# A graph network on one core: gather banks swapped, small steps and transposes re-laid, one transfer per stage buffer

### What is the reference?

```python
# layers, for each of 8 graphs: adj (2048, 2048), x (2048, 128)
deg = jnp.sum(adj, axis=-1)
dinv = jnp.power(deg + 1e-6, -0.5)
a = dinv[:, None] * adj * dinv[None, :]
h = relu((a @ x) @ W1 + b1) + x
h = relu((a @ h) @ W2 + b2) + h
x = (a @ h) @ W3 + b3 + h
# attention
h = x @ W_w.T + W_b
e = (h @ A) @ h.T
e = e + e.T
att = jax.nn.softmax(jnp.where(adj > 0, e, -9e15), axis=0)   # axis 1 of the batch
hp = relu((att * adj) @ h)
coeff = concat([x, hp], -1) @ gate_w + gate_b
out = coeff * x + (1 - coeff) * hp
```

### Which lines change?

The roles of the two PSUM halves are exchanged for the layers: the layers gather in `ps_e` (`bank`), and the weights' products, the projection `h` and the end's row transposes use `ps_z`; the transposes of x and `ut` use `ps_e`. The first unit of the next graph's layers so waits for the last masking of the scores and not for the ReLU out of `ps_z`. The ReLUs all go to ScalarE, some units later (except after the last graph). The last tile's product with the adjacency is made by VectorE alone in the two halves of columns that the gather reads, and GpSimd leaves it out. The first split of the next graph moves into the last attention tiles. Degree sum, root and Newton steps move ahead of the attention, into the end of the third layer, and so do the first two masks, between the splits of `ht` and `ut`. Four of the turns move from the last attention tile into the first layer, which has twelve in place of eight. A stage buffer is filled by one transfer in place of four, with eight neighbouring rows on a partition, so the turn writes with a stride of eight elements. The transposes and combinations of the end come some units later.

```diff
@@ -25,8 +25,8 @@
...
-ROWS_AT = (12, 13, 15, 17, 18, 19)
-END_AT = (17, 19, 20, 24, 26, 27)
+ROWS_AT = (12, 13, 15, 17, 22, 25)
+END_AT = (19, 22, 24, 25, 27, 28)
@@ -61,7 +61,10 @@
...
-SHARED = (0, 1, 2, 3, T - 2, T - 1)
+
+SHARED = (0, 1, 2, 3, T - 2)
+POOL_PRODUCTS = T - 1
+DVE_PRODUCTS = len(SHARED) + 2
 AHEAD = 7
@@ -124,15 +127,19 @@
 NEWTON = 5
+DEGREES_AT = 2 * UL + 30
 DINV_AT = 10
...
-TURN_AT = (2, 5, 7, 9, 11, 13, 15, 18)
+
+TURN_AT = (2, 2, 3, 3, 8, 8, 9, 14, 14, 15, 18, 19)
 TURNS = {t: (2 * (t - TG), 2 * (t - TG) + 1) for t in range(TG, T - 2)}
-TURNS[T - 1] = tuple(range(2 * (T - 2 - TG), NV - len(TURN_AT)))
-TURNS_LATE = TURNS[T - 1][2:]
+assert 2 * (T - 2 - TG) == NV - len(TURN_AT)
+
+
+RELU_AT = {3: (0, 1), 5: (2, 3)}
@@ -380,10 +387,9 @@
...
             J, r = v // (N // ROWS), v % (N // ROWS)
-            for q in range(Q):
-                col = q * (N // Q) + J * P
-                src = adj[b, r * ROWS:(r + 1) * ROWS, col:col + P].rearrange("(n c) j -> c n j", c=C)
-                sp.dma_start(stage[v % NSTG][q * C:(q + 1) * C], src).then_inc(s_stage[v % NSTG], 16)
+
+            src = adj[b, r * ROWS:(r + 1) * ROWS].rearrange("r (q J j) -> q r J j", q=Q, j=P)[:, :, J]
+            sp.dma_start(stage[v % NSTG][:], src).then_inc(s_stage[v % NSTG], 16)
@@ -487,12 +493,12 @@
...
                 act.wait_ge(s_zw, CHUNKS * b + i - 1)
-            nc.scalar.activation(tile_major(z_sb[g % 2][:]), by_tile(ps_z[g]), ACT.Copy).then_inc(s_zsb, 1)
-
-        def scalar_end(act, b):
+            nc.scalar.activation(tile_major(z_sb[g % 2][:]), by_tile(bank(g)), ACT.Copy).then_inc(s_zsb, 1)
+
+        def scalar_end(act, b, chunks=(0, 2)):
             act.wait_ge(s_pv, T * b + T)
-            for g in range(0, G, 2):
+            for g in chunks:
                 nc.scalar.activation(tile_major(tiles(gathered, g)), by_tile(ps_z[g]), ACT.Relu).then_inc(s_rel_act, 1)
@@ -501,10 +507,10 @@
...
                 if layer == 0:
-                    if since == 0:
+                    if since == 0 and not end:
                         split_x(act, b, end, 0, 0)
-                    if since == 2 and end:
-                        scalar_end(act, b - 1)
+                    if since in RELU_AT and end:
+                        scalar_end(act, b - 1, RELU_AT[since])
                     if 2 <= since < T + 1:
@@ -519,24 +525,27 @@
...
                     move_z(act, b, end, layer, 1)
-                if HI_ON_ACT[u]:
+                if HI_ON_ACT[u] and (u > 0 or not end):
                     make_hi(act, b, end, u)
...
                     summed += 1
+            if more:
+                degree_root(act, b + 1)
+                nc.scalar.activation(warm[:], wb_col[:, 0:1], ACT.Exp)
             move_z(act, b, end, L - 1, 2)
...
                 act.wait_ge(s_xt, G * b + g + 1)
-                nc.scalar.activation(tiles(x4_t, g), ps_z[g], ACT.Copy).then_inc(s_xtc, 1)
+                nc.scalar.activation(tiles(x4_t, g), bank(g), ACT.Copy).then_inc(s_xtc, 1)
...
                     act.wait_ge(s_out, OUT_INC * b)
-                nc.scalar.activation(natural(ht_hi[:], g), by_quadrant(bank(g)), ACT.Identity,
+                nc.scalar.activation(natural(ht_hi[:], g), by_quadrant(ps_z[g]), ACT.Identity,
                                      bias=wb_col[:, 0:1]).then_inc(s_hthi, 1)
@@ -545,7 +554,7 @@
...
                 act.wait_ge(s_ut, G * b + g + 1)
-                nc.scalar.activation(tiles(ut_hi, g), ps_z[g][:], ACT.Identity,
+                nc.scalar.activation(tiles(ut_hi, g), bank(g), ACT.Identity,
                                      bias=wb_col[:, 1:2]).then_inc(s_uthi, 1)
@@ -569,10 +578,6 @@
...
-            if more:
-                degree_root(act, b + 1)
-
-                nc.scalar.activation(warm[:], wb_col[:, 0:1], ACT.Exp)
             for i, (t0, t1) in enumerate(GROUPS):
@@ -592,6 +597,9 @@
...
                                          scale=MASK_SLOPE).then_inc(s_mask, 1)
+                if more and t == T - 2:
+                    split_x(act, b + 1, True, 0, 0)
+                    make_hi(act, b + 1, True, 0)
                 normalize(t)
@@ -624,8 +632,8 @@
...
             slot = v % NSTG
-            dve.wait_ge(s_stage[slot], 16 * Q * (STAGES[slot] * (k - 1) + stage_count(v, slot)))
-            dst = adj_t[:, J * TG:(J + 1) * TG, r * ROWS:(r + 1) * ROWS].rearrange("p t (n r) -> p t n r", r=C)
+            dve.wait_ge(s_stage[slot], 16 * (STAGES[slot] * (k - 1) + stage_count(v, slot)))
+            dst = adj_t[:, J * TG:(J + 1) * TG, r * ROWS:(r + 1) * ROWS].rearrange("p t (c n) -> p t n c", n=NB)
             src = stage[slot][:].rearrange("p n (t c) -> p t n c", t=TG)
@@ -692,19 +700,19 @@
...
                     t = g * TG + s
-                    last = nc.vector.scalar_tensor_tensor(out=feat[:, t], in0=bank(g)[:, s * P:(s + 1) * P],
+                    last = nc.vector.scalar_tensor_tensor(out=feat[:, t], in0=ps_z[g][:, s * P:(s + 1) * P],
                                                           scalar=dinv[:, t:t + 1], in1=feat[:, t],
...
                 t = g * TG + s
-                yp = bank(g)[:, s * P:(s + 1) * P]
+                yp = ps_z[g][:, s * P:(s + 1) * P]
                 last = nc.vector.scalar_tensor_tensor(out=yp, in0=yp, scalar=dinv[:, t:t + 1],
...
             dve.wait_ge(s_affine, (L - 1) * G * b + layer * G + g + 1)
-            nc.vector.scalar_tensor_tensor(out=tiles(feat, g), in0=bank(g), scalar=0.0, in1=tiles(feat, g),
+            nc.vector.scalar_tensor_tensor(out=tiles(feat, g), in0=ps_z[g], scalar=0.0, in1=tiles(feat, g),
                                            op0=ALU.max, op1=ALU.add).then_inc(s_h, 1)
@@ -712,7 +720,7 @@
...
             dve.wait_ge(s_gt, NG * b + i + 1)
-            rows, gates = group(bank(i % G), n)
+            rows, gates = group(ps_z[i % G], n)
             nc.vector.scalar_tensor_tensor(out=coef[:, t0:t1], in0=gates, scalar=gb[:], in1=coef_x[:, t0:t1],
@@ -741,16 +749,22 @@
...
+        def make_mask(dve, b, t):
+
+            dve.wait_ge(s_zw, CHUNKS * (b + 1) - 1 + t)
+            nc.vector.tensor_scalar(mask[t][:], adj_t[:, t], 0.0, None, ALU.is_le).then_inc(s_mask0, 1)
+
...
                 if layer == 0:
-                    if end and since in TURN_AT:
-                        turn(dve, b, NV - len(TURN_AT) + TURN_AT.index(since))
-                    if since == 0:
+                    for i, at in enumerate(TURN_AT):
+                        if end and at == since:
+                            if i == len(TURN_AT) - PER_J:
+                                dve.wait_ge(s_prob, POOL_PRODUCTS * b)
+                            turn(dve, b, NV - len(TURN_AT) + i)
+                    if since == 0 and not end:
                         split_x_lo(dve, b, 0, 0)
-                    if since == 1 and end:
-                        relu_gathered(dve, b - 1)
                     if 1 <= since < T:
@@ -768,25 +782,32 @@
...
                         split_x_lo(dve, b, layer, since - SPLIT_AT + TG)
+                if more and u == DEGREES_AT:
+                    degrees(dve, b)
                 if u + 1 < NU and HI_ON_DVE[u + 1]:
                     make_hi_dve(dve, b, end, u + 1)
-                if SPLIT_UNIT[u] and (layer == 0 or since >= 2):
+                if SPLIT_UNIT[u] and (since >= 2 or layer == 0 and (since == 1 or not end)):
                     make_lo(dve, b, u)
...
                 epilogue(dve, b, L - 1, g)
-            if more:
-                degrees(dve, b)
+                if more and g == 1:
+                    for i in range(NEWTON):
+                        newton_step(dve, b + 1, i)
             for g in range(G):
+                if g == 0:
+                    make_mask(dve, b, 0)
                 dve.wait_ge(s_hthi, G * b + g + 1)
                 nc.vector.scalar_tensor_tensor(
-                    out=natural(ht_lo[:], g), in0=by_quadrant(bank(g)), scalar=wb_col[:, 0:1],
+                    out=natural(ht_lo[:], g), in0=by_quadrant(ps_z[g]), scalar=wb_col[:, 0:1],
                     in1=natural(ht_hi[:], g).bitcast(F32),
...
                 dve.wait_ge(s_spill[g], 16 * b + 16)
-                nc.vector.scalar_tensor_tensor(out=tiles(ut_lo, g), in0=ps_z[g], scalar=wb_col[:, 1:2],
+                nc.vector.scalar_tensor_tensor(out=tiles(ut_lo, g), in0=bank(g), scalar=wb_col[:, 1:2],
                                                in1=tiles(ut_hi, g).bitcast(F32), op0=ALU.add,
                                                op1=ALU.subtract).then_inc(s_utlo, 1)
+                if g == 0:
+                    make_mask(dve, b, 1)
@@ -794,11 +815,6 @@
...
-
-            def make_mask(t):
-
-                dve.wait_ge(s_zw, CHUNKS * (b + 1) - 1 + t)
-                nc.vector.tensor_scalar(mask[t][:], adj_t[:, t], 0.0, None, ALU.is_le).then_inc(s_mask0, 1)
@@ -819,19 +835,22 @@
...
                 inverse_total(t)
-                if t in SHARED:
+                if t == T - 1:
```

(71 more changed lines are left out.)

### What did one profiled run look like?

The page is one execution under the profiler, slowest core; times in us unless marked ns, Lnnn a source line. Parts: engine busy times, 40 slices in busy tenths (PEclk is TensorE's granted clock), DMA queues, the critical chain, the costliest instruction groups (busy, mean ns, idle before and its releaser), DMA issues.

```text
span 2282.0 us, 26053 instructions
## 1 busy us (share of the span) xinstructions
PE 2151.1 (94%) x8296; PEld 1449.8 (64%) x8296; DVE 1825.0 (80%) x2719; ACT 1593.2 (70%) x2495; POOL 591.1 (26%) x217
## 2 busy tenths in 40 slices
PE   0699999999999999999999999999999999999997
PEld 0477666766577755776657766677656766577754
DVE  5777879878898788987888878987779878898754
ACT  3687775877758777686757867587775877755474
POOL 0001460015500164011720127101470015500164
PEclk9999999999999999999999999999999999999999
DMA  9243476435845377453765428553475435830001
GB/s 263 88 147 123 108 168 153 160 130 130 174 129 174 105 159 172 136 176 97 162 148 161 161 76 194 128 185 123 106 168 152 159 129 131 176 81 1 35 14 43
DMA packets 357719, 303.81 MB, mean 133 GB/s; under 512 B 25680, under 2 KB 316624, under 8 KB 357584
## 3 DMA queue, kind: packets, MB, share of 16 engines
q1 hardware_dynamic: 334608, 285.37, 46.7%
q10 hardware_dynamic: 22976, 16.79, 3.0%
HBM read 276.89 MB, written 25.17 MB: 132 GB/s over the span
## 4 chain that ended last, share of the span: by engine, by line
PE 79%; DVE 14%; DMA 2%; issue 2%; POOL 1%; ACT 1%; SPq 1%; DVEq 0%; POOLq 0%; ACTq 0%
PE ps_z L992 17%; PE ps_z L880 14%; PE ps_z L887 10%; PE ps_z L889 10%; PE ps_z L891 9%; PE ps_e L976 4%; PE ps_e L978 4%; PE ps_e L980 4%; DVE a_lo L683 4%; DVE ps_e L703 2%; PE ps_e L902 2%; DMA first<-in_adj_dram 2%; DVE prob L814 2%; DVE feat L707 1%; PE ps_z L951 1%
## 5 line engine op out<-in xcount | busy, mean ns | idle before, releaser
L683 DVE TENSOR_TENSOR a_lo<-adj_t,a_hi 128x1024 fp32r<-128x1024 f32 x560 | 679.9, 1234 | 103.9 <-ACT a_hi L480 101.0
L480 ACT ACTIVATE a_hi<-adj_t 128x1024 fp32r<-128x1024 f32 x496 | 514.5, 1052 | 177.3 <-PE ps_z L891 176.1
L1026 POOL TENSOR_TENSOR prob<-prob,adj_t 128x2048 f32<-128x2048 f32 (+1 forms) x128 | 478.9, 3742 | 257.6 <-ACT prob L590 257.6
L992 PE MATMUL ps_z<-prob,h_norm 128*128 128x512 f32 x1024 | 459.6, 593 | 11.6 <-issue 10.4
L887 PE MATMUL ps_z<-a_hi,xs_lo 128*128 128x512 f32 x1120 | 411.3, 448 | 17.1 <-ACT gathered L496 8.4
L880 PE MATMUL ps_z<-adj_t,xs_full 128*128 128x512 f32 x832 | 381.6, 592 | 0.0
L889 PE MATMUL ps_z<-a_hi,xs_hi 128*128 128x512 f32 x1120 | 349.0, 393 | 0.0
L1015 POOL TENSOR_TENSOR feat<-feat,bias 128x512 f32<-128x512 f32 x32 | 66.5, 2077 | 1081.0 <-DVE xs_lo L668 1081.0
L891 PE MATMUL ps_z<-a_lo,xs_hi 128*128 128x512 f32 x1120 | 345.8, 390 | 0.0
L992 PEld LDWEIGHTS ps_z<-prob,h_norm 128*128 128x128 f32 x1024 | 192.9, 189 | 215.5 <-issue 206.1
L630 DVE STREAM_TRANSPOSE adj_t<-stage 128x1024 f32<-128x1024 f32 x224 | 269.5, 1228 | 20.1 <-POOL prob L1026 13.7
(11 more groups left out here) (88 smaller groups left out, 2139.2 us busy)
## 6 DMA issues: line engine op xcount, KB each, us to landing
deg_rows<-in_adj_dram SPq DMA_DIRECT2D x224, 512.0 KB, 4.5
stage<-in_adj_dram SPq DMA_DIRECT2D x896, 128.0 KB, 3.3
first<-in_adj_dram SPq DMA_DIRECT2D x32, 256.0 KB, 14.9
first<-in_adj_dram ACTq DMA_DIRECT2D x32, 256.0 KB, 13.0
x_dram<-feat SPq DMA_DIRECT2D x32, 256.0 KB, 2.4
feat<-in_x_dram SPq DMA_DIRECT2D x60, 128.0 KB, 3.8
h_dram<-h_rows SPq DMA_DIRECT2D x40, 192.0 KB, 2.2
h_in<-h_dram ACTq DMA_DIRECT2D x120, 64.0 KB, 3.3
```

Source lines behind the costliest of these rows:

```text
L480: nc.scalar.activation(a_hi[BUFFER[u]][:], half_columns(t, h), ACT.Copy).then_inc(s_hi_act, 1)
L683: nc.vector.tensor_tensor(a_lo[BUFFER[u]][:], half_columns(t, h), a_hi[BUFFER[u]][:].bitcast(F32), ALU.subtract).then_inc(s_lo, 1)
L992: last = nc.tensor.matmul(ps_z[g], h_norm[t % 2][:], natural(prob[t % RINGC][:], g), start=t == 0, stop=t == T - 1)
L1026: nc.gpsimd.tensor_tensor(r, r, adj_t[:, t, cols], ALU.mult).then_inc(s_prob, 1)
```

### How long did it take before?

| what | value |
|---|---|
| device time, median of three runs | 2284.97 us (2284.93 to 2286.39) |
| the profiled execution: its own time, and its span | 2283.87 us, 2282.0 us |
| TensorE (PE) busy | 2151.1 us, 94% of the span |
| VectorE (DVE) busy | 1825.0 us, 80% |
| ScalarE (ACT) busy | 1593.2 us, 70% |
| GpSimd (POOL) busy | 591.1 us, 26% |
| PE busy in each stretch of 280 us between 340 and 2020 us | 273.2 to 274.6 us |
| chain that ended last, by engine | PE 79%, DVE 14%, DMA 2%, waiting for nothing shown 2% |
| granted TensorE clock, mean | 0.997 |

### Faster or slower?

Run time went up by 28.7%.

The changed kernel takes 2940.5 us (median of six runs, 2932.7 to 2951.6) beside 2285.4 us before: ratio 1.287, interval 1.285 to 1.290. It is 28.7% slower, where 1.5% faster was forecast.

What follows compares the result with a forecast made beforehand. The prediction took TensorE, busy 94% of the span, to bound the kernel, with gains only at the joints: 10.4 + 8.4 + 3 + 12.6 = 34 us, giving 2251 us, range 2240 to 2266.

Steps and rivals of the forecast that it cites:

- its reserve: Allowance against the gains: 1 us for the fuller first layer and late end of previous graph, none for the single transfer.
- The way to the other side: Staging turn with strided writes takes about 2.4 us, not 1.23: about 2370 us; any slowdown over 0.2% had chance 0.06.
- The term for the joint from attention to layers: Where attention hands over to layers, TensorE's waits go: 10.4 and 8.4 us, plus some 3 for ready splits.
- last gather without GpSimd's product: End of attention: the last gather no longer waits for GpSimd's half product, 1.3 us a graph, 10.4 in all.
- first unit without the ReLU: Start of layers: the first unit no longer waits 1.2 us for the ReLU out of the same banks, 8.4 in all.
- ready splits: Start of layers: splits already made for the first two units may give some 0.4 us a graph, 3 in all.
- The term for the Newton steps: From layers to attention: moving Newton steps to idle time removes TensorE's 1.8 us wait for the masking, 12.6 in all.
- VectorE's load in the first layer: Each first layer: four more turns (4.9 us), less 1.7 us of ReLU, with only some 3 us to spare on VectorE.

### Why was the prediction wrong?

**The main cause.** The forecast held that one transfer in place of four costs nothing. It is the main loss: the kernel before with only this edit took 2932.4 us beside 2283.1, 649 us more, and the changed kernel takes 2940.5; with four transfers put back the changed kernel took 2351.7, 589 us less. The new transfer has the four quadrants as its outermost dimension. The trace shows it as a flat 87 GB/s at about a quarter of the DMA share, against bursts of 200 to 300 GB/s before. A stage buffer of 512 KB takes 6.1 us; an attention tile with two of them takes 12.2 us in place of 6.2, and the twelve buffers that are turned in the first layer, in place of eight, stretch that too. With two quadrants a transfer the rate was 44 GB/s and the time 4214.5 us. With one transfer of the same size and pieces, laid out over 128 partitions (which puts rows and columns in other places than the kernel needs), it was 2350.1 us, so neither the single transfer nor the small pieces are what is slow. The profile does not number the DMA engines: that the bytes go over 4 of the 16 is read from the share and from these rates. The Trainium skill, page "DMA: Bandwidth & Descriptors", section "Why a DMA increments its semaphore by 16 and not by 1", says that the number of engines is the largest, up to 16, that divides the slowest dimension of both sides, and that transfers from SyncE or ScalarE take the lowest-numbered ones. By that rule the old transfer (32 partitions outermost) has 16, the new one (4 quadrants on one side, 128 partitions on the other) has 4, and the one with two quadrants has 2. The flat 87 and 44 GB/s and the old bursts agree with these numbers; which of the 16 engines they are, no row shows.

**The step that failed.** Of its reserve the forecast kept "none of the single transfer": it put that term at nothing and gave no reason, and it measured 649 us. What the transfer had to deliver stood in the trace of the kernel before. Where two buffers go to each attention tile, from 1110.00 to 1134.70 us, the 16 DMA engines were busy 93% of the time and moved 187 GB/s. A transfer that fills almost all the engines' time cannot be moved to a quarter of them for nothing.

**The way to the other side was half named.** The forecast's rival was that a turn that writes with a stride of eight elements takes 2.4 us and makes the kernel 2370 us, within the 6% that it gave to any slower outcome. It does take longer: 2.07 us in place of 1.23. In the changed kernel with four transfers put back, so that only this was left of the new staging, the time was 2351.7 us, against 2263.0 with the contiguous turn: 89 us, enough alone to turn the gain into a loss. In the changed kernel most of it seems to hide behind the wait for the buffers: 649 for the transfer, plus 89, less the gain of 20, would be 718 us, and it is 655. The Trainium skill, page "SBUF — State Buffer", section "Door 1: The DMA port swizzle", says that consecutive accesses within a line of 16 bytes run at full bandwidth and that each access to a new line pays. By that rule a write stride of 32 bytes pays with each element; the turn's time agrees, though only this one stride was run.

**The clock fell as well.** Not in the forecast: with TensorE's pauses its granted clock falls. After a pause of 9.4 us in the changed kernel's first layer, the matmuls that follow take 1.06 us a pair in place of 0.62, at the lower of the two levels (1.2 and 2.4 GHz), for some 4.5 to 5 us:

```profile
2641.35 1.19 PE L900 MATMUL ps_e<-a_hi,xs_lo 128*128 128x512 f32 x2 [9.41 <-DVE a_lo L691]
...
2644.04 1.06 PE L900 MATMUL ps_e<-a_hi,xs_lo 128*128 128x512 f32 x2
...
2646.42 0.62 PE L900 MATMUL ps_e<-a_hi,xs_lo 128*128 128x512 f32 x2
```

The mean clock of the run was 0.90 in place of 0.997, and TensorE was busy 2356.8 us in place of 2151.1 with the same 8296 matmuls. How much of the loss that is, no run shows. In the attention it can cost little: from 2560 to 2585 us, at a mean clock of 0.77, TensorE was busy 14.0 of 25 us and waited 11.0 for VectorE, so slower matmuls only shorten its wait there. In the first layer, where it is behind VectorE after each pause, they may add to the time.

**What was right in kind, and mis-sized.** With the old staging in it, the change does win at the joints between attention and layers, where TensorE stood still, but 20 us of the forecast 34 (2263.0 beside 2283.1 us). The term for the joint from attention to layers was 2.9 us a graph (last gather without GpSimd's product, first unit without the ReLU, ready splits); the time from the last gathers to the first unit fell by 3.4 us. The term for the Newton steps was the whole wait of 12.6 us behind the masking. That wait fell to 1.7 us, but the first gather of the attention now waits 0.5 us a graph for VectorE's product, 3.6 in all, so about 7 us are left of the term. And the forecast said that it kept 1 us against VectorE's load in the first layer, but its 2251 us is already 2285.0 less 34, so nothing was kept; TensorE's wait for a_lo, the low part of the split adjacency that VectorE makes, went from 6.5 to 14.5 us. The listed waits, 31.4 and 1.3 us that went against 8.0 (a_lo), 3.6 and 1.7 that came or stayed, make 19 us net, which is about the measured gain. That it is the four extra turns that make a_lo late was argued, not tried alone.

**A wait that was misread.** The forecast read that the last gather waits for GpSimd's half of the product with the adjacency, 2.36 us from 888.37. That half ended at 890.73, and the gather began at 891.91, 0.1 us after the end of VectorE's own half. This took 2.86 us where the one before it, with GpSimd idle, took 1.21:

```profile
885.50 1.21 DVE L823 TENSOR_TENSOR prob<-prob,adj_t 128x1024 f32<-128x1024 f32 x1
...
888.95 2.86 DVE L823 TENSOR_TENSOR prob<-prob,adj_t 128x1024 f32<-128x1024 f32 x1
...
891.91 3.67 PE L992 MATMUL ps_z<-prob,h_norm 128*128 128x512 f32 x8 [1.30 <-issue]
```

So the term came true by another way than its reason: with GpSimd's half left out, VectorE's two products of the last tile took 1.20 to 1.22 us each in the kernel with the old staging, and the wait is gone. The new wait of the first gather has the same source: in that kernel VectorE's half for it, begun at 1066.37 beside GpSimd's, took 1.91 us.

### What carries over to other kernels?

Before a transfer is merged or its layout rewritten, look at the outermost dimension of both sides and at the rate that the buffer needs: here four quadrants outermost gave 87 GB/s, two gave 44, and two such transfers issued one after the other did not run side by side. A flat rate with a share of about a quarter or an eighth, and, when transfers queue up, an issue as long as the transfer, are how it showed. The share of the DMA engines in the stretch that needs the buffers (93% here) says how much room there is. A merged transfer and a re-laid turn are two changes: price the write stride of the VectorE operation by itself, and judge the rest of a bundle with that part as it was, or a gain like the 20 us here is buried.

### What did the runs show of the hardware that was not expected?

- With pieces of 512 bytes the rate was 44 GB/s at two quadrants and 87 at four, which is 22 GB/s for an engine if 2 and 4 are at work. It does not scale to 16: 187 GB/s at a share of 93% in the kernel before are 12.6 GB/s for a busy engine. Why was not tried. The issue of such a transfer on SyncE's queue took 5.96 us (median) where the queue was backed up, against 0.45 us for one of the four before, and 0.54 us for one transfer of the same size over 128 partitions.
- The stream transpose of 128x1024 float32 took 1.24 us with contiguous writes and 2.0 to 2.2 us with a write stride of 32 bytes, whichever way the buffer had been filled.
- A VectorE product of 128x1024 float32 (both factors in SBUF) took 1.20 to 1.21 us when GpSimd was idle at its start. Of the 48 in the kernel before, 25 began while GpSimd was making its own product; 24 of these ended 1.08 to 1.09 us after GpSimd's did, and the other 1.02 us after, however early they had begun, and took up to 3.39 us. So VectorE got its turn only at about GpSimd's end. The masking, which reads PSUM, took 1.21 us at 1072.49, while GpSimd was making a product.
- VectorE's Newton steps on 128x16 elements took 0.38 to 0.96 us each before, while GpSimd was adding the bias to the rows of h, and 0.17 to 0.18 us each at their new place, with GpSimd idle. No run took the two apart, so that GpSimd is the reason here too is a reading and not shown.
